# Attention scores as 64x64 blocks in column tiles, two probability transposes a head, opening reordered

## What was changed

Each head's scores become 64x64 blocks, one for each segment, written to columns k*64 of the bank: the first half of the partitions holds one segment of a pair, the second half the other, so that neighbouring matmuls address different halves of TensorE's columns. The mask is one 128x64 tile, put in by two matmuls. Queries are no longer swapped. Maxima and exponentials go over 64 columns in place of 128. The probabilities of two k are transposed together (two transposes a head in place of four) and copied in two pieces of 64 partitions into prob_t, whose other blocks are set to zero once. The third application writes two 64-partition results in place of one sum of two zero-padded products. Both scores stand behind the third application in every step; in steps without an output projection the sixth projection moves ahead of update 2. In the opening, normalisation and sigma are put in another order.

```diff
--- before.py
+++ after.py
@@ -88,7 +88,7 @@
         looked_f = looked[:, :].bitcast(fp32)
         ident = sb("ident", [P, P])
         ident_b = sb("ident_b", [P, P], bf16)
-        mask_b = sb("mask_b", [P, P], bf16)
+        mask_b = sb("mask_b", [P, SEG], bf16)
         z_first = sb("z_first", [P, V1])
         small = sb("small", [P, 40])
         spare, eps_t = small[:, 0:7], small[:, 7:8]
@@ -108,7 +108,7 @@
         idx_now = sb("idx_now", [P, LW], i32, attn)
         hit = sb("hit", [P, 2, LW], fp32, attn)
         w_acc = sb("w_acc", [P, LW], fp32, attn)
-        prob = sb("prob", [P, HU, TPB, P], fp32, attn)
+        prob = sb("prob", [P, HU, TPB, SEG], fp32, attn)
 
 
         sig_k = sb("sig_k", [P, HU, KS], fp32, attn)
@@ -208,10 +208,6 @@
         NFT_GU = NJ
         NFT = NFT_GU + NC * NJ // 4
 
-        def swapped(t):
-
-            return t.rearrange("p (k two s) -> p k two s", two=2, s=SEG)[:, :, ::-1, :]
-
         def runs(t, tb, h):
 
             return t.rearrange("p r (u g h a) -> p u h r g a", u=2, h=HU, a=NA)[:, tb % 2, h]
@@ -358,12 +354,12 @@
                                             base=0, pattern=[[-1, P]], channel_multiplier=1))
             in_turn(nc.gpsimd.tensor_copy(ident_b[:, :], ident[:, :]))
 
-            in_turn(nc.gpsimd.memset(mask_b[:, :], NEG))
-            for lo, col in ((0, SEG), (SEG, 0)):
-                part = mask_b[lo:lo + SEG, col:col + SEG]
-                in_turn(nc.gpsimd.memset(part, 0.0))
+            in_turn(nc.gpsimd.memset(mask_b[:, :], 0.0))
+            for lo in (0, SEG):
+                part = mask_b[lo:lo + SEG, :]
                 in_turn(nc.gpsimd.affine_select(out=part, in_=part, compare_op=ALU.is_ge, fill=NEG, base=0,
                                                 pattern=[[-1, SEG]], channel_multiplier=1))
+            in_turn(nc.gpsimd.memset(prob_t[:, :, :, :], 0.0))
 
             nc.gpsimd.memset(looked[:, :], -1).then_inc(pads_set, 1)
 
@@ -533,8 +529,7 @@
                 if i < 2:
                     copy(k_raw[:, h, :], src)
                 else:
-                    nc.scalar.activation(swapped(q_raw[:, h, :]), src.rearrange("p (k two s) -> p k two s", two=2, s=SEG),
-                                         ACT.Copy, scale=SCALE)
+                    nc.scalar.activation(q_raw[:, h, :], src, ACT.Copy, scale=SCALE)
                 if not (first and i < 2):
                     act.wait_ge(sig_done, 4 * w + i - 1)
 
@@ -554,7 +549,7 @@
             def softmax_exp(w, h):
                 act.wait_ge(max_done, 2 * w + h + 1)
                 for k in range(TPB):
-                    done = nc.scalar.activation(prob[:, h, k, :], sx[h][:, k * P:(k + 1) * P], ACT.Exp,
+                    done = nc.scalar.activation(prob[:, h, k, :], sx[h][:, k * SEG:(k + 1) * SEG], ACT.Exp,
                                                 bias=s_negmax[:, h, k:k + 1])
                 done.then_inc(prob_done, 1)
 
@@ -604,7 +599,11 @@
 
                 def pt(h):
                     act.wait_ge(pt_done, 2 * u + h + 1)
-                    copy(prob_t[:, h], tr[h][:, :].rearrange("p (k s) -> p k s", s=P)).then_inc(pt_out, 1)
+                    for lo in range(2):
+                        rows = slice(lo * SEG, (lo + 1) * SEG)
+                        halves = prob_t[rows, h].rearrange("p (k e) (c s) -> p k (e c) s", e=2, c=2)
+                        copy(halves[:, :, 2:0:-1] if lo else halves[:, :, 0:4:3],
+                             tr[h][rows, 0:2 * P].rearrange("p (k c s) -> p k c s", c=2, s=SEG)).then_inc(pt_out, 1)
 
                 def attT(h):
                     act.wait_ge(attT_done, 2 * u + h + 1)
@@ -619,7 +618,8 @@
                         else:
                             act.wait_ge(rden_done, 6 * u + 2 * (seg - 1) + h + 1)
                         rows = slice((1 - b) * SEG, (2 - b) * SEG)
-                        nc.scalar.activation(att_mem[rows, h, seg - 1, :], cb[h][rows, b * V1:b * V1 + DK],
+                        to = rows if seg == 1 else slice(b * SEG, (b + 1) * SEG)
+                        nc.scalar.activation(att_mem[to, h, seg - 1, :], cb[h][rows, b * V1:b * V1 + DK],
                                              ACT.Copy, scale=r_den[rows, h, b:b + 1])\
                             .then_inc(am_read if b else am_half, 1)
 
@@ -684,7 +684,7 @@
                     first_rstd(1)
                 if i == 1:
                     split_hi(0, V_)
-                if i == 2:
+                if i == 3:
                     first_rstd(2)
                 if i in (3, 5):
                     for c in range(NC):
@@ -801,8 +801,6 @@
             aggregate(1)
             statistics(slice(2 * TPB, 3 * TPB))
             refine(1)
-            normalise(1)
-            aggregate(2)
 
             def betas_ready(n):
 
@@ -835,7 +833,7 @@
             def softmax_max(w, h):
 
                 dve.wait_ge(s_done, 2 * w + h + 1)
-                nc.vector.reduce_max(s_negmax[:, h, :], sx[h][:, :].rearrange("p (k t) -> p k t", t=P), AX.X,
+                nc.vector.reduce_max(s_negmax[:, h, :], sx[h][:, 0:TPB * SEG].rearrange("p (k t) -> p k t", t=SEG), AX.X,
                                      negate=True).then_inc(max_done, 1)
 
 
@@ -952,15 +950,13 @@
                 pv(1, 0)
                 pv(1, 1)
 
-                with_wo = t % 2 == 0
                 for h in range(HU):
                     att_sum(h)
                 for h in range(HU):
                     applied_last(h)
-                    if front and h == (1 if with_wo else 0):
-                        softmax_max(w, 0)
-                if front:
-                    softmax_max(w, 1)
+                for h in range(HU):
+                    if front:
+                        softmax_max(w, h)
                 for h in range(HU):
                     attT_rest(h)
                     if h == 0 and not (last and t >= NB - 2):
@@ -970,9 +966,11 @@
                 other(range(NFT_GU, NFT))
 
             sigma(0, 0, 0, first=True)
+            normalise(1)
+            aggregate(2)
+            sigma(0, 0, 1, first=True)
             statistics(slice(3 * TPB, NT))
             aggregate(3)
-            sigma(0, 0, 1, first=True)
             refine(2)
             normalise(2)
             for c in range(NC):
@@ -1031,10 +1029,10 @@
 
 
             pe.wait_ge(pool_set, 3)
-            for _ in range(10):
+            for _ in range(14):
                 mm(sx[1][:, :].rearrange("p (k t) -> p k t", t=P), ident_b[:, :],
                    ident_b[:, :].unsqueeze(1).to_broadcast((P, TPB, P)), start=True, stop=True)
-            pe.wait_ge(pool_set, 8)
+            pe.wait_ge(pool_set, 7)
             pe.wait_ge(zeros_set, 8)
             def transpose_x(t):
                 for n in range(t * TPB, (t + 1) * TPB):
@@ -1076,11 +1074,15 @@
 
                 pe.wait_ge(proj_out, 6 * w + 2 + h + 1)
                 out_ = sx[h]
-                mm(out_[:, :].rearrange("p (k t) -> p k t", t=P), ident_b[:, :],
-                   mask_b[:, :].unsqueeze(1).to_broadcast((P, TPB, P)), start=True, stop=False)
+                for lo in range(2):
+                    mm(out_[lo * SEG:(lo + 1) * SEG, 0:TPB * SEG].rearrange("p (k t) -> p k t", t=SEG),
+                       ident_b[:, lo * SEG:(lo + 1) * SEG], mask_b[:, :].unsqueeze(1).to_broadcast((P, TPB, SEG)),
+                       start=True, stop=False)
                 for k in range(TPB):
-                    done = mm(out_[:, k * P:(k + 1) * P], q_raw[:, h, k * P:(k + 1) * P],
-                              k_raw[:, h, k * P:(k + 1) * P], start=False, stop=k == TPB - 1)
+                    for lo in range(2):
+                        at = (2 * (k - k % 2) + 2 * (lo ^ (k % 2)) + k % 2) * SEG
+                        done = mm(out_[lo * SEG:(lo + 1) * SEG, k * SEG:(k + 1) * SEG], q_raw[:, h, at:at + SEG],
+                                  k_raw[:, h, at:at + SEG], start=False, stop=k == TPB - 1)
                 done.then_inc(s_done, 1)
 
             def wo(n, part, out_):
@@ -1212,8 +1214,9 @@
                                           mem[:, h, b, :], start=True, stop=True)
                         else:
                             for a in range(2):
-                                done = mm(cb[h][:, 0:V1], sig[:, par, h, (4 + 6 * a) * SEG:(6 + 6 * a) * SEG],
-                                          mem[:, h, 1 - a, :], start=a == 0, stop=a == 1)
+                                block = 4 + 7 * a
+                                done = mm(cb[h][a * SEG:(a + 1) * SEG, 0:V1], sig[:, par, h, block * SEG:(block + 1) * SEG],
+                                          mem[:, h, 1 - a, :], start=True, stop=True)
                         done.then_inc(app_done, 1)
 
                 def pt(h):
@@ -1222,13 +1225,14 @@
                     else:
                         pe.wait_ge(skn_out, 2 * u + 2)
                     pe.wait_ge(prob_done, 2 * u + h + 1)
-                    for k in range(TPB):
```

(17 more changed lines are left out.)

## The program it belongs to

```python
# x: (8, 256, 256); H = 16 heads, DK = DV = 128, SEG = 64, so 4 segments a sequence
def step(carry, seg):                      # one segment of 64 tokens, all heads
    mem, z = carry
    qq, kk, vv = seg
    sigma_q = elu(qq) + 1.0
    scores = einsum('bhsk,bhtk->bhst', qq, kk) / scale       # within the segment only
    scores = where(tril(64, 64), scores, -inf)
    att_dot = softmax(scores, axis=-1) @ vv
    att_mem = sigma_q @ mem / (sigma_q @ z)
    sigma_k = elu(kk) + 1.0
    delta = vv - sigma_k @ mem / (sigma_k @ z)
    mem_new = mem + einsum('bhsk,bhsv->bhkv', sigma_k, delta)
    z_new = z + sigma_k.sum(axis=-2, keepdims=True).transpose(0, 1, 3, 2)
    att = beta * att_mem + (1.0 - beta) * att_dot
    return (mem_new, z_new), att.reshape(B, SEG, H * DV) @ Wo
xn = layernorm(x)                          # q, k, v = xn @ Wq, Wk, Wv
s = scan(step)                             # over the four segments
g = silu(ffn(xn))                          # ffn weights are lut[idx], 16 entries
out = x + s * g
```

## Baseline

| what | value |
|---|---|
| median of 3 runs | 896.88 us (896.6 to 897.53) |
| the profiled execution | 896.43 us, its span 894.6 us |
| PE (TensorE matmul) busy | 866.6 us, 97% |
| POOL (GpSimd) busy | 669.4 us, 75% |
| DVE (VectorE) busy | 617.6 us, 69% |
| ACT (ScalarE) busy | 516.1 us, 58% |
| granted TensorE clock, mean | 0.998 |
| ACT, exponentials of the scores, 128x128, x256 | 74.1 us, 391 ns each |
| ACT, copies of the transposed probabilities, 128x512, x64 | 37.8 us, 590 ns each |
| DVE, maxima of the scores, 128x512, x64 | 43.7 us, 686 ns each |

### One profiled run, no edit

The page is one execution under the profiler, slowest core; times in us unless marked ns, Lnnn a source line. Parts: engine busy times, 40 slices in busy tenths (PEclk is TensorE's granted clock), DMA queues, the critical chain, the costliest instruction groups (busy, mean ns, idle before and its releaser), DMA issues.

```text
span 894.6 us, 19543 instructions
## 1 busy us (share of the span) xinstructions
PE 866.6 (97%) x6140; PEld 792.0 (89%) x6140; DVE 617.6 (69%) x1670; ACT 516.1 (58%) x1285; POOL 669.4 (75%) x603
## 2 busy tenths in 40 slices
PE   7999999999999999999999999999999999999997
PEld 4888988898989898998889888989898988899997
DVE  8787776878587877777677867786777766743322
ACT  5866665656565656665666646565656466633332
POOL 4999979876996879787978698769968799523323
PEclk9999999999999999999999999999999999999999
DMA  7400010000000010001000100001000000000112
GB/s 237 137 1 1 8 61 2 0 6 29 31 1 6 0 61 1 0 6 60 1 0 6 60 1 0 6 16 45 1 6 0 25 1 1 14 25 24 36 47 59
DMA packets 20986, 22.93 MB, mean 26 GB/s; under 512 B 1888, under 2 KB 18624, under 8 KB 20928
## 3 DMA queue, kind: packets, MB, share of 16 engines
q1 hardware_dynamic: 20928, 22.33, 8.0%
HBM read 15.76 MB, written 2.11 MB: 20 GB/s over the span
## 4 chain that ended last, share of the span: by engine, by line
PE 75%; DVE 13%; issue 5%; POOL 3%; ACT 2%; DVEq 0%; DMA 0%; POOLq 0%; ACTq 0%
PE pj L1028 9%; PE pj L1030 9%; PE pj L1029 9%; PE cb L1199 7%; PE cb L1211 6%; PE sx L1082 4%; PE sx L1029 4%; PE sx L1030 4%; PE sx L1028 4%; PE tr L1257 3%; PE sx L1239 3%; PE tr L1226 2%; DVE mem L874 2%; DVE att L911 2%; PE tr L1239 2%
## 5 line engine op out<-in xcount | busy, mean ns | idle before, releaser
L381 POOL TENSOR_SCALAR hit<-idx_now,small 128x544 f32<-128x544 int32 x128 | 281.1, 2196 | 9.5
L387 POOL TENSOR_TENSOR w_acc<-w_acc,hit 128x272 f32<-128x272 f32 x256 | 201.2, 807 | 13.2
L622 ACT ACTIVATE att_mem<-cb,small 64x128 f32<-64x128 f32 x256 | 92.7, 362 | 51.8 <-DVE small L882 45.6
L1028 PE MATMUL pj<-xT_hi,w_hi 128*128 128x512 f32 x254 | 111.0, 437 | 0.1
L889 DVE SCALAR_TENSOR_TENSOR delta<-cb,small,vb 64x128 f32<-64x128 f32 x256 | 89.7, 350 | 17.6 <-ACT att_mem L622 3.7
L1030 PE MATMUL pj<-xT_hi,w_lo 128*128 128x512 f32 x254 | 100.5, 396 | 0.0
L1029 PE MATMUL pj<-xT_lo,w_hi 128*128 128x512 f32 x254 | 99.9, 393 | 0.0
L557 ACT ACTIVATE prob<-sx,small 128x128 f32<-128x128 f32 x256 | 74.1, 391 | 39.3 <-DVE small L838 39.3
L487 ACT ACTIVATE v<-pj 128x512 f32<-128x512 f32 x64 | 37.6, 588 | 95.5 <-PE pj L1030 95.4
L480 POOL TENSOR_TENSOR hT_lo<-h_f,hT_hi 128x512 fp32r<-128x512 f32 x24 | 32.4, 1357 | 78.3 <-ACT hT_hi L487 78.3
L874 DVE TENSOR_TENSOR mem<-cb,mem 128x258 f32<-128x258 f32 x128 | 54.3, 425 | 48.5 <-PE cb L1199 46.5
(11 more groups left out here) (155 smaller groups left out, 2489.0 us busy)
## 6 DMA issues: line engine op xcount, KB each, us to landing
idx_now<-looked SPq DMA_DIRECT2D x8, 272.0 KB, 2.4
looked<-w_acc SPq DMA_DIRECT2D x8, 272.0 KB, 2.4
xn<-in_L_attn_x SPq DMA_DIRECT2D x4, 512.0 KB, 6.9
w_raw<-in_L_attn_Wk SPq DMA_DIRECT2D x8, 256.0 KB, 2.9
w_raw<-in_L_attn_Wq SPq DMA_DIRECT2D x8, 256.0 KB, 3.4
w_raw<-in_L_attn_Wv SPq DMA_DIRECT2D x8, 256.0 KB, 3.7
xn<-in_L_attn_Wo SPq DMA_DIRECT2D x1, 2048.0 KB, 8.2
x_in<-in_L_attn_x SPq DMA_DIRECT2D x16, 128.0 KB, 2.6
```

The source lines that it names most:

```text
L381: nc.gpsimd.tensor_scalar(hit[:, k % 2, :], idx_now[:, :], float(k), lut_bc[:, k:k + 1], ALU.is_equal, ALU.mult).then_inc(hit_done, 1)
L387: done = nc.gpsimd.tensor_tensor(w_acc[:, cols], w_acc[:, cols], hit[:, k % 2, cols], ALU.add)
L622: nc.scalar.activation(att_mem[rows, h, seg - 1, :], cb[h][rows, b * V1:b * V1 + DK], ACT.Copy, scale=r_den[rows, h, b:b + 1])\
L1028: mm(out_, a_hi, b_hi, start=first, stop=False)
```

## Measured

Change in run time: -0.56%.

The changed kernel takes 891.68 us (median of 20 runs, 886.31 to 898.21), the kernel before 896.84 us (20 runs, 895.95 to 897.69): ratio 0.9944, 95% interval 0.9927 to 0.996, so about 5 us faster. The profiled execution took 890.34 us, its span is 888.5 us and its mean granted clock 0.991.

A forecast was written before the change was run, and what follows sets the result against it. TensorE was taken to set the attention stage's time: 897 - 44 (scores 20, transposes 14, third application 10) + 17 (waiting 16, first turn about 1) = 870 us, between 847 and 895; faster 0.84.

The forecast's parts named there:

- What TensorE loses comes off the end: Attention stage: TensorE, busy 197.19 of 200.00 us, sets the time, so its savings shorten the run until another engine's chain takes over.
- Scores, forecast at 20 us less: Scores and mask on TensorE, 72 us over 64 heads: sixteen quarter-size matmuls a head were taken to save 20 us.
- the upper bound the prediction had named: Scores on TensorE: if neighbours in two column tiles run side by side, about half goes, 36 us.
- Two transposes fewer a head, 14 us: Prob transposes on TensorE: four a head become two, 0.11 us each over 64 heads, saving 14 us.
- The third application, 10 us: Third application on TensorE, 256 matmuls in 28 us: halves if its tiles overlap; a saving of 10 us was taken.
- New waiting of 1 us in 16 steps, 16 us: Att transposes in steps without output projection: TensorE waits 1 us more for VectorE's last sum, 16 us given back.
- its part at 1 us, in the first turn: First turn, GpSimd busy 22.70 of 24.00 us: TensorE's saving is partly lost there, about 1 us.
- ScalarE and the opening: ScalarE's two 64-partition copies cost about what narrower exponentials save; the opening's new order is worth under 1 us.
- The strongest way to the other side: Scores on TensorE: no tile overlap, 0.07 us a small matmul, 15 us more; about 914 us; slower given 0.11.

## Looking back

### Why the prediction was wrong in its size

The prediction was 870 us, 27 us faster, from 44 us less on TensorE and 17 us given back. Measured were 891.68 us, 5 us faster. The direction was right, the size was not.

The main cause: in the 16 of 32 steps that hold no output projection, the late part of the step is set by VectorE's chain and not by TensorE. The chain runs from update 2 of the memory through the value products and the sum of att to the att transposes, which end the step. In a t=3 step (the last of the four blocks of a pair of heads) this part took 5.71 us before the change and 5.78 after it, although TensorE had about 1.8 us less to do in it. With 0.9 us of VectorE's work in it left out of the changed kernel it took 4.84 us, and the whole kernel fell from 891.68 to 872.28 us.

- **"What TensorE loses comes off the end" failed.** This step rested on TensorE being busy 197 of 200 us. The average hid two kinds of step. Those with an output projection have about 5.6 us more for TensorE, and there the saving shows: 26.4 us became 25.0 and 25.3. Those without were already balanced: the timeline before showed 0.38 us of waiting for VectorE ahead of the att transposes, and VectorE worked without a gap from update 2 to their release. There 2 us less on TensorE gave nothing: 21.67 (t=1) and 20.96 us (t=3) became 22.78 and 21.08. In sum that is -14.5 us and +8.4 us.
- **Scores, forecast at 20 us less, mis-sized.** The column tiles overlap: a head's scores with the mask went from 1.12 to 0.55 us, 36 us in the run, the upper bound the prediction had named. With the halves in succession in place of alternating, the starts were 0.046 us apart instead of 0.027. The Trainium skill, "TensorE: Matmul & The Clock Gate", Part 3, says that small matmuls addressed to different tiles of the array run concurrently. The trace agrees with it by these two distances.
- **Two transposes fewer a head, 14 us, right. The third application, 10 us, was 13 us** (0.89 to 0.49 us for two heads). By these distances TensorE was spared 63 us, more than forecast, and the kernel kept 5.
- **"New waiting of 1 us in 16 steps, 16 us" was right in its place and too small.** TensorE waited 1.1 us ahead of the att transposes, and another 0.8 to 0.9 us ahead of the second head's scores, which was not foreseen: they are written to the bank that the value products use, and VectorE has to read it out first. Together 32.1 us, against 5.2 us before. The waits of the memory applications for VectorE also grew, from 4.8 to 12.2 us. With only the old order put back the kernel took 880.91 us, so the new order costs 10.8 us.
- **Why the order costs that.** In steps without an output projection it puts the sixth projection (1.4 us) ahead of update 2 where the first head's scores stood. With large scores (1.12 us) this is nearly an even exchange, and the new order alone on the kernel before changed nothing (895.99 against 896.66 us). With small scores (0.55 us) update 2 starts 0.5 us later in a t=3 step (15.33 us into it against 14.81) and 1.05 us later in a t=1 step (16.88 against 15.83). The late part of the step starts with update 2 and keeps its length, so the step gets longer by nearly that: 0.40 and 1.07 us.
- **GpSimd has a share in it.** The prediction put its part at 1 us, in the first turn. The first four steps behind the opening took 95.4 us before and 96.1 after, so nothing of the saving arrived there. With GpSimd's look-ups cut to 8 of 544 columns the changed kernel took 880.71 us, 11 us less, but 28.8 us of the 32.1 us of waits stayed, so GpSimd does not set the pace. More than half of the 11 us lie in t=1 steps (22.78 to 21.79 us), where update 2 then starts at 16.23 us in place of 16.88, in the new order all the same. So in these steps the lateness of update 2 is in part VectorE working beside GpSimd; the old order was not tried without look-ups, and the shares stay open. The Trainium skill, "SBUF — State Buffer", Who interferes with whom, says that a VectorE instruction with two SBUF inputs contends with a GpSimd instruction that reads SBUF. The trace agrees, as VectorE's sigma operation on 384 columns took a median of 0.56 us without the look-ups and 0.67 us with them (longest 0.87 and 1.11).
- **The clock is not the cause.** With unneeded matmuls put into TensorE's waits its granted clock was 0.994 or more in all runs, and the kernel still took 889.85 us.
- **ScalarE and the opening** came out as forecast. The exponentials took 13.6 us less (74.1 to 60.5) and the copies of the transposed probabilities 10.1 us more (37.8 to 47.9). The opening ended at 47.99 us in place of 48.04.
- **The strongest way to the other side** (tiles that do not overlap, 0.07 us for each small matmul, 914 us) did not occur: the distance is 0.027 us.

### What to carry to other kernels

A busy share of TensorE of 98% over a long stretch can still contain steps that another engine sets: take one step of each kind, and where even 0.4 us of waiting stands ahead of a group, look at whether the releasing engine had any gap before it. Count a saving only in the steps where the engine has no such neighbour, here half of them.

When filler work shrinks, place it anew: an order that was neutral with 1.1 us pieces cost 11 us with 0.55 us pieces. What stands ahead of the start of the other engine's chain delays all of it.

### What the runs showed of the hardware

TensorE's granted clock fell to half (1.2 of 2.4 GHz) for 3.4 us, just after a step of the changed kernel whose end held waits of 0.77 and 1.09 us (PEclk is the granted clock, in parts of 2.4 GHz):

```profile
core 0: us, PE busy (x) PEld busy (x) DVE busy (x) ACT busy (x) POOL busy (x), PEclk, DMA share, GB/s
398.00:399.00 1.00, 0.29 (x8) 0.29 (x10) 0.93 (x5) 0.00 (x0) 1.00 (x1) 1.00 0.00 0
399.00:400.00 1.00, 0.47 (x18) 0.33 (x12) 1.00 (x5) 0.00 (x0) 0.98 (x1) 1.00 0.00 0
400.00:401.00 1.00, 0.44 (x5) 0.45 (x5) 0.93 (x6) 0.00 (x0) 0.94 (x2) 1.00 0.00 0
401.00:402.00 1.00, 1.00 (x5) 0.83 (x4) 0.62 (x2) 0.67 (x4) 1.00 (x2) 0.62 0.00 0
402.00:403.00 1.00, 1.00 (x3) 0.73 (x3) 0.22 (x1) 0.74 (x3) 0.90 (x2) 0.50 0.00 0
403.00:404.00 1.00, 1.00 (x5) 0.77 (x4) 0.47 (x1) 0.31 (x1) 1.00 (x1) 0.50 0.00 0
404.00:405.00 1.00, 1.00 (x6) 0.88 (x5) 0.00 (x0) 1.00 (x4) 0.85 (x2) 0.67 0.00 0
```

The step that it hit took 26.72 us instead of 25.27. It happens after some of these waits and not after others: five of the six other steps of this kind (t=0) took 25.24 to 25.28 us. The kernel before spreads over 1.7 us in 20 runs, the changed one over 11.9 us: its five runs of the lowest mean clock (0.981 to 0.984) have spans of 892.8 to 896.4 us, its four of the highest (0.993 and 0.994) 884.5 to 888.0 us. With matmuls in the waits the clock stayed at 0.994 or more and the spread was 4.3 us, but the median fell by only 1.8 us.

The distance between small matmuls depends on their order: fp32 matmuls with 64 columns of weights and 64 moving columns start 0.046 us apart within one half of the columns and 0.027 us when the halves alternate (one run of the former). The 128x128 ones of the kernel before start 0.11 us apart.
